# Two column tiles in every block, straight-line engine programs and a PSUM bank for the update products in a graph layer

## The chip, the cores and the metric

The kernel runs on one core of a Trainium2 chip. The metric is device time in microseconds (us) of one execution. Before the change the median of 3 runs is 2003.32 us (1994.57 to 2006.13). The execution that the profiler recorded took 1992.91 us; its span, from the first to the last instruction, is 1990.8 us.

## The reference

The computation is one layer of a graph network, followed by a layer norm. There are 12,500 nodes with 128 features, and 212,500 edges that are sorted by their destination.

```
msg  = relu(concat(x[src], edge_attr) @ W_msg + b_msg)         # one row per edge
mean = segment_sum(msg, dst) / max(count(dst), 1)              # one row per node
h    = concat(x, mean) @ W_upd + b_upd
h    = layernorm(h) * gamma + beta
x1   = relu(h + x)
out  = layernorm(x + x1)
```

Everything is float32.

## The kernel before

**Tiling.** The edges are cut into 104 blocks of 16 tiles of 128 edges. Four tiles make a group, so a block has four groups, `s` = 0 to 3. The first half of `W_msg` is applied to all nodes ahead of the blocks: `y = x @ W_msg[0:128] + b_msg` goes to a table `y_rows` in device memory. For each tile GpSimd (POOL) then fetches the 128 rows `y[src]` with one indirect DMA (`gather`, L563) into the buffer `rows`, a ring of 8 groups.

**A group on its way.** TensorE (PE) multiplies the edges of the group by the second half of `W_msg` into a PSUM bank (`edge_products`, L665). VectorE (DVE) adds the gathered rows to it into `msg` (the add, L1086), ScalarE (ACT) applies the relu in place (L483), and PE sums the messages of the group by destination with a one-hot matrix (`sum_group`, L690 for the sums and L694 for the counts), two groups later (`SUM_LAG`). The one-hot of a block is made by one DVE instruction at the block's start (L921). The banks of the edge products are four, one for each `s`; the products of a group wait until the add of the group four before has read its bank.

**Column tiles.** For a few tiles of each block the rows are not gathered. The columns of the transposed x, which lies in SBUF, are copied one by one into `turned_x`, each by an instruction of 128 partitions by 4 bytes whose source address is in a register, and PE multiplies them by the first half of `W_msg` (L667). An even block has 2 such tiles and an odd one 1 (`COLUMN_TILES`). DVE and ACT share the copies (L1029 and L453): during an odd block they copy for the even block behind it, 112 columns on DVE in chunks of 16 and 12 and 144 on ACT in chunks of 20 and 16; during an even block 56 and 72, in one chunk for each `s`. Ahead of each chunk the engine loads as many registers from the column list in SBUF (`load_columns`). SyncE (SP) brings the list of each block there by a DMA of 1 KB (L359). At `s` = 3 of a block both DVE and ACT wait for the list of the block after the next, DVE ahead of its add and ACT ahead of its relu.

**Node updates.** Two blocks behind the edges, one tile of 120 nodes is finished per block. ACT copies a segment of the sums out of PSUM (L463), DVE adds the overflow of the segment before (`first`, L1033, at the end of `s` = 3), PE makes three products (`update_tile`, L703 to L705) straight after the last group of the block, into the segment's own bank, and DVE does the rest in `second` (behind `s` = 0 of the next block), `third` (behind `s` = 2) and `fourth` (behind `s` = 0 of the block after that). ACT takes the two square roots in between (L443). All DVE steps of an update count up one semaphore, `upd_step`.

**Order.** Each engine has its own program, in which the order is written out by hand; engines meet by semaphores. SP's queue is in order too: for each block `fetch` issues the edge load (1 MB, L366), the store of a finished node tile (L330), the two loads of a node tile (L326, L327; they wait for the x buffer, that is for step 9 of an update, L1001 in `third`) and then the column list (L359). Blocks 6 to 101 are run by a loop of 24 rounds with four blocks in the body (`QUADS`, `QUAD`) on SP, ACT, PE and DVE; the waits in it compare with values computed from the loop's register. POOL's program has no loop. Blocks 0 to 5 and 102 to 103 stand outside the loop.

Of the kernel before, what the change touches and what calls it, by code (L numbers as in the profile page):

```python
# [46 lines left out]
COLUMN_TILES = (2, 1)  # L47
# [3 lines left out]
DVE_CHUNKS = (((16, 12),) * 4, ((16,), (16,), (12,), (12,)))  # L51
ACT_CHUNKS = (((20, 16),) * 4, ((20,), (20,), (16,), (16,)))
# [5 lines left out]
QUAD = 4  # L58
SUM_LAG = 2

# [24 lines left out]
def graph_layer(nc, xT, x_rows, edgesT, src_tiles, dst_tiles, dst_rows, w_msg, b_msg, w_upd, b_upd, gamma, beta,  # L85
# [11 lines left out]
    assert (NB - 2 - LISTED) % QUAD == 0 and LISTED % 2 == 0  # L97
# [8 lines left out]
    with ExitStack() as ctx:  # L106
# [45 lines left out]
        hid = sb("hid", [P, 1, F])  # L152
# [101 lines left out]
        upd_step = sem("upd_step")  # L254
# [27 lines left out]
        STEPS = 11  # L282
        X_READ = 9
        QUADS = (NB - 2 - LISTED) // QUAD
        UPDATES = NB - LAG + 1

# [14 lines left out]
        def block_of(i, half):  # L301
            return 2 * i + half
# [30 lines left out]
        def _(sp):  # L333
# [27 lines left out]
            def fetch(i, half, stores=True, loads_again=True, lists=True):  # L361

                b = block_of(i, half)

                sp.wait_ge(z_ready, GROUPS * (b - 2) + GROUPS)
                sp.dma_start(edge_buf[:, half, :], edgesT[bass.ds(b, 1), :, :].rearrange("a p n -> p (a n)"))\  # L366
                  .then_inc(edges_in[half], 16)
                if stores:

                    sp.wait_ge(upd_step, STEPS * (b - 4))  # L370
                    node_store(sp, b - 5, 1 - half, out_stored[1 - half])
                if loads_again:

                    sp.wait_ge(upd_step, STEPS * (b - 4) + X_READ)
                node_load(sp, b - 2, half, node_in[half])
                if lists:

                    blocks_copied = i + half - LISTED // 2
                    sp.wait_ge(dve_columns[1 - half], DVE_PARTS[1 - half] * blocks_copied + 1)
                    sp.wait_ge(act_columns[1 - half], ACT_PARTS[1 - half] * blocks_copied + 1)  # L380
                    column_list(b + 1, 1 - half)

            fetch(1, 0, stores=False, loads_again=False, lists=False)
            fetch(1, 1, stores=False, loads_again=False, lists=False)
            fetch(2, 0, stores=False, lists=False)
# [4 lines left out]
            fetch(2, 1, lists=False)  # L390
            with sp.Fori(0, QUADS) as k:
                for q in range(QUAD):
                    fetch(LISTED // 2 + 2 * k + q // 2, q % 2)
            fetch(NB // 2 - 1, 0)
            fetch(NB // 2 - 1, 1, lists=False)

            t0 = NB - LAG
            sp.dma_start(x_last[0:NT, :, :], x_rows[t0 * NT:NTILES * NT, :].rearrange("(t p) f -> p t f", p=NT))\
              .then_inc(last_in, 16)

            for t in (t0 - 3, t0 - 2, t0 - 1):
                sp.wait_ge(upd_step, STEPS * (t + 1))
                node_store(sp, t, t % 2, out_stored[t % 2])
            sp.wait_ge(upd_step, STEPS * UPDATES)
# [7 lines left out]
            with sp.If(broken != 0):  # L412
                sp.nop().then_inc(g_stored, 16)
                with sp.Fori(0, NB) as b:

                    sp.wait_ge(g_start, 1)
                    sp.wait_ge(g_z, GROUPS * b + 1)
                    sp.dma_start(edge_buf[:, 0, :], edgesT[b, :, :]).then_inc(g_edges_in, 16)
                with sp.Fori(0, NTILES) as t:
                    node_load(sp, t, 0, g_node_in)  # L420

                    sp.wait_ge(upd_step, STEPS * (t + UPDATES + 1))
                    node_store(sp, t, 0, g_stored)
                sp.wait_ge(g_stored, 16 * NTILES + 16)
# [4 lines left out]
        def _(act):  # L429
# [27 lines left out]
            def copy_segment(i, half, bank):  # L457

                n = block_of(i, half) - LAG
                act.wait_ge(sums_ready, GROUPS * (n + 1) + GROUPS)  # L460
                if not (isinstance(n, int) and n == 0):
                    act.wait_ge(roll_done, n)
                act.activation(seg_sums[:, half, :, :].rearrange("p a n -> p (a n)"), banks[:, bank, 0:2 * SEG], ACT.Copy)\  # L463
                   .then_inc(seg_copied, 1)

            def relu(i, half, updates=True, roots=True, ahead=False, listed=False, bank=None):
                b = block_of(i, half)
                slot = 1 - half
                at = ACT_FIRST[slot]
                if ahead:  # L470
                    values = load_columns(slot, at, ACT_CHUNKS[slot][0][0])
                for s in range(GROUPS):
                    chunks, following = chunks_of(ACT_CHUNKS[slot], s)
                    for k in range(len(chunks) if ahead else 1):
# [3 lines left out]
                        if k == 0:  # L478

                            if s == GROUPS - 1 and listed:  # L480
                                act.wait_ge(columns_in[half], 16 * (i + 2 - LISTED // 2))
                            act.wait_ge(added[GROUPS * half + s], i + 1)
# [3 lines left out]
                    if s == 2 and updates:  # L486
                        copy_segment(i, half, bank)
                    if s in (1, 3) and roots:
                        square_root(b - LAG - 1, s // 2)
# [14 lines left out]
            relu(0, 0, updates=False, roots=False)  # L504
# [13 lines left out]
            relu(0, 1, updates=False, roots=False)  # L518
            relu(1, 0, roots=False, bank=seg_bank(0))
            relu(1, 1, bank=seg_bank(1))  # L520
            relu(2, 0, listed=True, bank=seg_bank(2))
            for half in range(2):
                act.nop().then_inc(act_columns[half], 1)
            relu(2, 1, ahead=True, listed=True, bank=seg_bank(3))
            with act.Fori(0, QUADS) as k:
                for q in range(QUAD):
                    relu(LISTED // 2 + 2 * k + q // 2, q % 2, ahead=True, listed=True, bank=seg_bank(LISTED + q - LAG))
            relu(NB // 2 - 1, 0, bank=seg_bank(NB - 2 - LAG))
            relu(NB // 2 - 1, 1, bank=seg_bank(NB - 1 - LAG))
            square_root(UPDATES - 2, 0)  # L530
            act.wait_ge(sums_ready, NS)
            act.activation(seg_last[:, 0:2, :, :].rearrange("p t a n -> p t (a n)"),
                           banks[:, seg_bank(NB - LAG):seg_bank(NB - LAG) + 2, 0:2 * SEG], ACT.Copy).then_inc(last_copied, 1)
            square_root(UPDATES - 2, 1)
# [18 lines left out]
        def _(pool):  # L553
# [13 lines left out]
            def gather_block(b):  # L567


                for s in range(GROUPS):  # L570
                    slot = GROUPS * (b % 2) + s
                    tiles = tiles_with_edges(GROUPS * b + s)
                    if s == GROUPS - 1:
                        tiles = min(tiles, GROUP - COLUMN_TILES[b % 2])

                    pool.wait_ge(added[slot], b // 2)
                    for j in range(tiles):
# [53 lines left out]
        def _(pe):  # L631
# [24 lines left out]
            def edge_products(s, edges, early=None, turned=None, column_tiles=0):  # L656


                for j in range(GROUP):
# [4 lines left out]
                    z = zp[:, s, j * F:(j + 1) * F]  # L664
# [43 lines left out]
            def update_tile(n, half, bank, landed_at):  # L708
                pe.wait_ge(node_in[half], landed_at)
                update(n, products_of(bank), lambda _: xT_buf[:, half, :],  # L710
                       lambda _: seg_sums[:, half, 0, 0:NT], lambda _: seg_sums[:, half, 1, 0:NT])
# [11 lines left out]
            for i in range(YGROUPS // YRING - 2, YGROUPS // YRING):  # L723
                for k in range(YRING):
                    y_products(i, k)
                    group = early_after(i, k)
                    if group is not None:
                        pe.wait_ge(edges_in[0], 16)
                        pe.wait_ge(turned_back, group + 1)
                        edge_products(group, edge_buf[:, 0, :], early=group).then_inc(z_ready, 1)  # L730
# [13 lines left out]
            def run_block(i, half, early=False, updates=True, turned=False, bank=None, zeroed=None):  # L744
                b = block_of(i, half)
                block_places = load_places(GROUPS * b - SUM_LAG, GROUPS)
                for s in range(GROUPS):
                    group = GROUPS * b + s
                    if s == 0:
                        pe.wait_ge(edges_in[half], 16 * (i + 1))  # L750
# [4 lines left out]
                    if turned and s == GROUPS - 1:  # L755

                        pe.wait_ge(dve_columns[half], DVE_PARTS[half] * (i - LISTED // 2 + 1) + 1)
                        pe.wait_ge(act_columns[half], ACT_PARTS[half] * (i - LISTED // 2 + 1) + 1)
                    edge_products(s, edge_buf[:, half, :], early=group if early else None,
                                  turned=turned_x[:, half, :] if turned else None, column_tiles=COLUMN_TILES[half]).then_inc(z_ready, 1)  # L760
                    if s == SUM_LAG:
                        pe.wait_ge(onehot_ready, b + 1)

                        pe.wait_ge(seg_zeroed, SEGMENTS if zeroed is not None else b + SEGMENTS - 2)
                    sum_group(group - SUM_LAG, (s - SUM_LAG) % GROUPS, half if s >= SUM_LAG else 1 - half, block_places[s])
                    if s == GROUPS - 1 and updates:
                        if early:
                            pe.wait_ge(consts_in, 16 * 4)
                        update_tile(b - LAG, half, bank, 32 * i)

            run_block(0, 1, early=True, updates=False, zeroed=SEGMENTS)
            run_block(1, 0, early=True, bank=seg_bank(0), zeroed=SEGMENTS)
            run_block(1, 1, bank=seg_bank(1))
            pe.wait_ge(column_f_made, 1)
            for c in range(MOST_TILES):
# [492 lines left out]
```

## Time and profile before

| what | value |
|---|---|
| median of 3 runs | 2003.32 us (1994.57 to 2006.13) |
| profiled execution | 1992.91 us, span 1990.8 us |
| PE busy | 77% |
| PE weight load busy | 73% |
| DVE busy | 71% |
| ACT busy | 69% |
| POOL busy | 74% |
| mean granted TensorE clock | 0.664 of full speed |

No engine is above 77% busy. Busy shares leave out what an engine's sequencer does by itself: loads of registers, waits and branches. Where an engine idles for such a thing, the views say "issue". The work of the 104 blocks lies between about 66 and 1968 us of the span; before it come the y table and the preparation of the lists, behind it the last node tiles.

### The profile page before, as it was taken

How to read it: one execution, taken by the hardware profiler on the slowest of the kernel's cores; microseconds unless marked ns; L12 is line 12 of the kernel's file. 1: busy time of each engine (PE TensorE's matmuls, PEld its weight loads, DVE VectorE, ACT ScalarE, POOL GpSimd, SP SyncE). 2: the span in 40 equal slices, each digit the busy share in tenths (PEclk: the TensorE clock that was granted, in tenths of full speed). 3: DMA queues.
4: the chain of work that ended last, by engine and by line, in shares of the span. 5: the costliest groups of instructions: out<-in, count | busy, mean ns of one | idle time of the engine just before them, and what ended most of it. 6: DMA issues, size and time to landing. Idle time of an engine off the chain costs nothing. (4 is left out here: it accounts for less than half of the span.)

```text
span 1990.8 us, 51237 instructions
## 1 busy us (share of the span) xinstructions
PE 1525.1 (77%) x9590; PEld 1455.0 (73%) x9591; DVE 1417.5 (71%) x10523; ACT 1376.6 (69%) x11251; POOL 1472.4 (74%) x1526
## 2 busy tenths in 40 slices
PE   6978778778778778778767878778768767678776
PEld 5977677777777767768767878767767767677776
DVE  4477767767767767767767767777767777777775
ACT  0267777777777777777777777777777777777772
POOL 7677777777777777777777777777777777777770
PEclk7976666666666666665667565666766767766666
DMA  9744334343343343343343343343343443433430
GB/s 289 239 141 127 104 127 126 104 126 126 106 126 120 110 127 110 120 126 107 123 126 120 110 127 103 126 127 105 126 126 103 127 126 104 126 119 108 126 118 28
DMA packets 126055, 247.19 MB, mean 124 GB/s; under 512 B 45273, under 2 KB 84500, under 8 KB 112324
## 3 DMA queue, kind: packets, MB, share of 16 engines
q1 hardware_dynamic: 75339, 141.70, 21.6%
q0 software_dynamic: 48480, 99.38, 17.3%
q10 hardware_dynamic: 1921, 3.43, 0.6%
q14 instruction: 303, 2.48, 0.4%
q8 instruction: 12, 0.20, 0.0%
HBM read 231.27 MB, written 13.12 MB: 123 GB/s over the span
## 5 line engine op out<-in xcount | busy, mean ns | idle before, releaser
L563 POOL DMA_INDIRECT rows<-y_rows,src_idx x1419 | 1376.4, 970 | 436.5 <-issue 431.3
L453 ACT ACTIVATE acc<-acc 128x4 uint8 x10512 | 1062.7, 190 | 192.4 <-issue 188.0
L665 PE MATMUL banks<-wm,edge_buf 128*128 128x128 f32 x3328 | 721.9, 378 | 1.0 <-DVE acc L1121 1.0
L1029 DVE COPY acc<-acc 128x4 uint8 x8176 | 646.1, 195 | 44.3 <-issue 44.1
L690 PEld LDWEIGHTS banks<-acc,msg 128*128 128x128 f32 x3328 | 598.0, 269 | 71.7 <-issue 71.3
L690 PE MATMUL banks<-acc,msg 128*128 128x48 f32 x3328 | 591.8, 338 | 62.9 <-DVE banks L928 59.0
L665 PEld LDWEIGHTS banks<-wm,edge_buf 128*128 128x128 f32 x3328 | 613.9, 273 | 18.7 <-issue 1.2
L483 ACT ACTIVATE msg<-msg 128x512 f32<-128x512 f32 x416 | 258.9, 622 | 289.2 <-DVE msg L1086 255.1
L1086 DVE TENSOR_TENSOR msg<-banks,rows 128x512 f32<-128x512 f32 x404 | 276.5, 685 | 233.5 <-DMA acc<-columns_of_blocks 130.0
L703 PE MATMUL banks<-wu,xT_buf 128*120 128x128 f32 x204 | 66.7, 422 | 364.7 <-DVE acc L1033 364.4
L703 PEld LDWEIGHTS banks<-wu,xT_buf 128*120 128x120 f32 x204 | 41.1, 254 | 375.1 <-issue 319.7
L921 DVE TENSOR_TENSOR acc<-iota_f,dst_rel 128x768 f32<-128x768 f32 x104 | 99.3, 955 | 85.2 <-issue 84.7
L694 PE MATMUL banks<-acc,ones 128*32 128x48 bf16 x1664 | 128.6, 202 | 0.0
L694 PEld LDWEIGHTS banks<-acc,ones 128*32 128x32 bf16 x1664 | 76.8, 103 | 29.6
L443 ACT ACTIVATE stdev<-moments,eps 120x1 f32<-120x1 f32 (+1 forms) x206 | 59.0, 287 | 54.2 <-issue 38.7
L964 DVE RECIPROCAL rstd<-stdev 120x1 f32<-120x1 f32 (+1 forms) x206 | 33.7, 163 | 88.2 <-issue 83.6
L667 PE MATMUL banks<-wm,acc 128*128 128x128 f32 x292 | 89.6, 409 | 0.0
L667 PEld LDWEIGHTS banks<-wm,acc 128*128 128x128 f32 x292 | 76.8, 321 | 0.0
L953 DVE BATCH_NORM_STATS2 stats<-hid 120x6 f32<-120x128 f32 x204 | 60.0, 294 | 7.0
L463 ACT ACTIVATE acc<-banks 128x336 f32<-128x336 f32 x102 | 45.3, 444 | 25.5 <-issue 14.7
L563 POOL DMA_INDIRECT rows<-y_rows,first_idx x48 | 48.5, 1010 | 19.2 <-issue 19.2
L704 PE MATMUL banks<-wu,acc 128*120 128x128 f32 x210 | 57.0, 367 | 0.0
(91 smaller groups left out, 723.4 us busy)
## 6 DMA issues: line engine op xcount, KB each, us to landing
edge_buf<-edgesT SPq DMA_DIRECT2D x104, 1024.0 KB
rows<-y_rows,src_idx POOLq DMA_INDIRECT x1419
acc<-xT SPq DMA_DIRECT2D x25, 256.0 KB, 5.7
y_rows<-acc SPq DMA_DIRECT2D x25, 256.0 KB, 4.8
xT_buf<-xT SPq DMA_DIRECT2D x102, 60.0 KB
x_buf<-x_rows SPq DMA_DIRECT2D x102, 60.0 KB
out<-out_buf SPq DMA_DIRECT2D x102, 60.0 KB
acc<-columns_of_blocks SPq DMA_DIRECT2D x98, 1.0 KB
```

Of the source, the lines that this page charges most:

```text
L453: ins = act.activation(x_bytes[:, 4 * to:4 * to + 4], x_bytes[:, bass.ds(value - COLUMN_BASE, 4)], ACT.Copy)
L483: act.activation(msg[:, s, :], msg[:, s, :], ACT.Relu).then_inc(relu_done, 1)
L563: pool.indirect_dma_start(into[:, j * F:(j + 1) * F], None, table, bass.IndirectOffsetOnAxis(ap=indices[:, tile:tile + 1].bitcast(U32), ax ...
L665: last = pe.matmul(z, edges[:, tile * P:(tile + 1) * P], wm[:, 1, :], start=True, stop=x_cols is None)
L667: last = pe.matmul(z, x_cols, wm[:, 0, :], start=False, stop=True)
L690: pe.matmul(seg_places[:, bass.ds(place, WINDOW)], msg[:, s, j * F:(j + 1) * F], onehot[:, half, GROUP * s + j, :], start=False, stop=(j = ...
L694: last = pe.matmul(seg_places[0:COUNTED, bass.ds(place + SEG, WINDOW)], ones[:, 0:COUNTED], onehot[:, half, GROUP * s + j, :].bitcast(BF16 ...
L703: pe.matmul(own, x_t(t), wu[:, 0, :], start=True, stop=True, skip_group_check=True)
L921: dve.tensor_tensor(onehot[:, half, :, :], iota_f[:, 0:WINDOW].unsqueeze(1).to_broadcast([P, TILES, WINDOW]), dst_rel[:, b, :, :].rearrang ...
L953: ins = dve.bn_stats(stats[0:NT, which, t, :], r[:, t, :])
L1029: ins = dve.tensor_copy(x_bytes[:, 4 * to:4 * to + 4], x_bytes[:, bass.ds(value - COLUMN_BASE, 4)])
L1086: dve.tensor_tensor(msg[:, s, :], zp[:, s, :], rows[:, slot, :], ALU.add)\
```

## The change

- `COLUMN_TILES` becomes (2, 2): every block from 6 to 102 has two column tiles, and DVE and ACT copy 112 and 144 columns in each block from 5 to 101. The odd blocks from 7 to 101 gather 14 tiles in place of 15.
- The loops over blocks on SP, ACT, PE and DVE are gone. The blocks are written out, and every wait compares with a constant.
- In `fetch` the column list comes straight behind the edge load. It waits until DVE and ACT have copied from the list in the same slot.
- The edge products have three banks (`ZRING`) and the products of the update a bank of their own (`PRODUCTS` = 3). PE makes them at `s` = 1 of the next block, not at the end of `s` = 3.
- On DVE the overflow is added and the segment zeroed at `s` = 3, `second` comes at `s` = 2 of the next block, `third` at `s` = 1 and `fourth` at `s` = 3 of the block after that. ACT takes the second root at `s` = 2 and the first at `s` = 3. The scratch `hid` has two buffers, and three semaphores stand in place of `upd_step`.

```diff
-COLUMN_TILES = (2, 1)
+COLUMN_TILES = (2, 2)
...
-DVE_CHUNKS = (((16, 12),) * 4, ((16,), (16,), (12,), (12,)))
-ACT_CHUNKS = (((20, 16),) * 4, ((20,), (20,), (16,), (16,)))
+DVE_CHUNKS = (((16, 12),) * 4,) * 2
+ACT_CHUNKS = (((20, 16),) * 4,) * 2
...
-QUAD = 4
 SUM_LAG = 2
+ZRING = 3
+PRODUCTS = 3
...
+            def fetch(b):
                 sp.wait_ge(z_ready, GROUPS * (b - 2) + GROUPS)
+                sp.dma_start(edge_buf[:, b % 2, :], edgesT[b, :, :]).then_inc(edges_in[b % 2], 16)
+                if b >= LISTED and has_columns(b + 1):
+                    if has_columns(b - 1):
+                        sp.wait_ge(dve_columns[(b - 1) % 2], DVE_PARTS[(b - 1) % 2] * column_blocks(b - 1))
+                        sp.wait_ge(act_columns[(b - 1) % 2], ACT_PARTS[(b - 1) % 2] * column_blocks(b - 1))
+                    column_list(b + 1, (b + 1) % 2)
+                if b >= 6:
+                    sp.wait_ge(fourth_step, FOURTH * (b - 5))
+                    node_store(sp, b - 6, b % 2, out_stored[b % 2])
+                if b >= 3:
+                    load_node(b - 3)
+            def load_node(t):
+                if t >= 2:
+                    sp.wait_ge(third_step, THIRD * (t - 1))
+                node_load(sp, t, t % 2, node_in[t % 2])
...
             # ACT, relu(b), behind the group s
+                    if s == 2 and b >= LAG:
+                        copy_segment(b - LAG)
+                    if s == 2 and b >= LAG + 2:
+                        square_root(b - LAG - 2, 1)
+                    if s == 3 and b >= LAG + 1:
+                        square_root(b - LAG - 1, 0)
...
             # PE, run_block(b)
-                    pe.wait_ge(added[GROUPS * (1 - half) + s], i + half)
+                    pe.wait_ge(added[(group - ZRING) % RING], (group - ZRING) // RING + 1)
...
-                    if s == GROUPS - 1 and updates:
-                        update_tile(b - LAG, half, bank, 32 * i)
+                    if s == 1 and b >= LAG + 1:
+                        update_tile(b - LAG - 1)
...
             # DVE, run_block(b), behind the group s
-                    if s == 0 and b0 >= 4:
-                            fourth(out_stored[half], 16 * (i - 2))
-                    if s == 0 and b0 >= 3:
-                        second(node_in[1 - half], 32 * at_stats)
-                    if s == 2 and b0 >= 3:
-                        third()
-                    if s == 3 and b0 >= 2:
-                        first()
+                    if s == 1 and b >= LAG + 2:
+                        third(b - LAG - 2)
+                    if s == 2 and b >= LAG + 1:
+                        second(b - LAG - 1)
+                    if s == 3 and b >= LAG:
+                        roll(b - LAG)
+                        if b <= NB - SEGMENTS + LAG:
+                            zero_segments(seg_bank(b - LAG) - 4, seg_bank(b - LAG) - 3)
+                    if s == 3 and b >= LAG + 2:
+                        fourth(b - LAG - 2)
...
-            with dve.Fori(0, QUADS) as k:
-                for q in range(QUAD):
-                    run_block(LISTED // 2 + 2 * k + q // 2, q % 2, ahead=True, listed=True, residue=LISTED + q)
+            for b in range(LISTED, NB):
+                run_block(b)
+            third(UPDATES - 3)
+            second(UPDATES - 2)
+            fourth(UPDATES - 3)
...
+            roll_last().then_inc(roll_done, 1)
+            third(UPDATES - 2)
+            second_last, third_last, fourth_last = update_steps(
+                UPDATES - 1, REST, 0, x_last, xbeta_last, hid_last, hid_last, last_stats, 1,
+                xb_free=THIRD * (UPDATES - 1))
+            second_last(last_in, 16)
+            fourth(UPDATES - 2)
+            third_last()
+            fourth_last()
```

## Rows read from the trace of the kernel before

**Rows 1.** Timeline of POOL (start us, duration us, operation, idle before): its last gather.
```profile
1943.34 0.94 POOL L563 DMA_INDIRECT rows<-y_rows,src_idx  x1 [0.30 <-issue]
```

**Rows 2.** Timeline of DVE: one-hots of blocks 5 and 102, last add.
```profile
119.61 0.95 DVE L921 TENSOR_TENSOR acc<-iota_f,dst_rel 128x768 f32<-128x768 f32 x1
...
1941.28 0.94 DVE L921 TENSOR_TENSOR acc<-iota_f,dst_rel 128x768 f32<-128x768 f32 x1
...
1966.97 0.69 DVE L1086 TENSOR_TENSOR msg<-banks,rows 128x512 f32<-128x512 f32 x1
```

**Rows 3.** Waits of DVE, 119.6 to 1941.3 us (total us, times, longest us).
```profile
DVE msg L1086 <- DMA acc<-columns_of_blocks: 130.0, 92, 2.0
DVE acc L921 <- issue: 84.7, 23, 4.0
DVE msg L1086 <- PE banks L665: 84.5, 62, 1.5
...
DVE acc L1029 <- issue: 44.1, 170, 0.5
```

**Rows 4.** Waits of PE in the same window.
```profile
PE banks L703 <- DVE acc L1033: 356.1, 88, 9.0
```

**Rows 5.** Blocks 52 and 53: PE, PEld, DVE, ACT, POOL busy; clock, DMA share, GB/s.
```profile
1002.40:1019.70 17.30, 17.06 (x90) 16.56 (x90) 11.69 (x80) 11.37 (x95) 13.16 (x14) 0.52 0.31 94
1019.70:1039.90 20.20, 10.82 (x93) 10.05 (x90) 15.86 (x135) 16.73 (x140) 15.32 (x17) 0.74 0.46 143
```

**Rows 6.** Timeline of DVE: block 53's end, one-hots of blocks 54 and 55.
```profile
1034.28 0.29 DVE L1001 SCALAR_TENSOR_TENSOR hid<-hid,x_buf 120x128 f32<-120x128 f32 x1
...
1037.70 0.69 DVE L1086 TENSOR_TENSOR msg<-banks,rows 128x512 f32<-128x512 f32 x1 [1.37 <-DMA acc<-columns_of_blocks]
...
1043.19 0.96 DVE L921 TENSOR_TENSOR acc<-iota_f,dst_rel 128x768 f32<-128x768 f32 x1 [3.46 <-issue]
...
1057.51 0.95 DVE L921 TENSOR_TENSOR acc<-iota_f,dst_rel 128x768 f32<-128x768 f32 x1
```

**Rows 7.** Timeline of SP in block 53.
```profile
1034.73 0.36 SPq L326 DMA_DIRECT2D xT_buf<-xT  x1
...
1035.94 0.23 SPq L359 DMA_DIRECT2D acc<-columns_of_blocks  x1
```

**Rows 8.** Groups of instructions, 119.6 to 1941.3 us: xcount | busy us, mean ns | idle.
```profile
L453 ACT ACTIVATE acc<-acc 128x4 uint8 x10498 | 1061.4, 190 | 192.4 <-issue 188.0
...
L1029 DVE COPY acc<-acc 128x4 uint8 x8176 | 646.1, 195 | 44.3 <-issue 44.1
```

**Rows 9.** Waits of ACT, 119.6 to 1941.3 us.
```profile
ACT msg L483 <- DVE msg L1086: 223.3, 186, 2.5
ACT acc L453 <- issue: 188.0, 253, 4.1
ACT stdev L443 <- issue: 38.7, 97, 0.6
ACT acc L463 <- issue: 14.7, 49, 0.3
```

**Rows 10.** Timeline of ACT: the loop's end, then parts of block 55.
```profile
1044.49 2.01 ACT L453 ACTIVATE acc<-acc 128x4 uint8 x20 [3.10 <-issue]
...
1063.47 2.02 ACT L453 ACTIVATE acc<-acc 128x4 uint8 x20 [0.17 <-issue]
...
1067.50 1.63 ACT L453 ACTIVATE acc<-acc 128x4 uint8 x16 [0.44 <-issue]
...
1069.60 2.00 ACT L453 ACTIVATE acc<-acc 128x4 uint8 x20
1071.51 0.61 ACT L483 ACTIVATE msg<-msg 128x512 f32<-128x512 f32 x1
...
1073.95 0.45 ACT L463 ACTIVATE acc<-banks 128x336 f32<-128x336 f32 x1 [0.31 <-issue]
```

**Rows 11.** Timeline of PE: the first of the last node products.
```profile
1974.98 0.78 PE L703 MATMUL banks<-wu,acc 128*120 128x128 f32 x2 [3.77 <-DVE acc L1033]
```

More of the change, by code:

```diff
@@ L455, in copy_columns, with copy_segment, relu @@
                 ins.then_inc(act_columns[slot], 1)
[L457 to L468, printed above, removed]
+            def copy_segment(t):
+                act.wait_ge(sums_ready, GROUPS * (t + 1) + GROUPS)
+                if t > 0:
+                    act.wait_ge(roll_done, t)
+                act.activation(seg_sums[:, t % 2, :, :].rearrange("p a n -> p (a n)"), banks[:, seg_bank(t), 0:2 * SEG],
+                               ACT.Copy).then_inc(seg_copied, 1)
+            def relu(b):
+                slot = (b + 1) % 2
                 at = ACT_FIRST[slot]
+                ahead = has_columns(b + 1)
                 if ahead:
@@ L516, in _ @@
             act.dma_start(beta_b[:, :], beta.partition_broadcast(P)).then_inc(consts_in, 16)
[L518 to L530, printed above, removed]
+            for b in range(1, NB):
+                relu(b)
+            square_root(UPDATES - 3, 1)
             act.wait_ge(sums_ready, NS)
@@ L706, in update, with update_tile @@
                 last.then_inc(h_ready, 1)
[L708 to L711, printed above, removed]
+            def update_tile(t):
+                pe.wait_ge(node_in[t % 2], 32 * (t // 2 + 1))
+                if t == 0:
+                    pe.wait_ge(consts_in, 16 * 4)
+                else:
+                    pe.wait_ge(second_step, SECOND * t)
+                update(t, products_of(PRODUCTS), lambda _: xT_buf[:, t % 2, :],
+                       lambda _: seg_sums[:, t % 2, 0, 0:NT], lambda _: seg_sums[:, t % 2, 1, 0:NT])
             for k in range(YRING):
@@ L759, in run_block @@
-                    edge_products(s, edge_buf[:, half, :], early=group if early else None,
-                                  turned=turned_x[:, half, :] if turned else None, column_tiles=COLUMN_TILES[half]).then_inc(z_ready, 1)
+                    turned = None
+                    if has_columns(b) and s == GROUPS - 1:
+                        pe.wait_ge(dve_columns[half], DVE_PARTS[half] * column_blocks(b))
+                        pe.wait_ge(act_columns[half], ACT_PARTS[half] * column_blocks(b))
+                        turned = turned_x[:, half, :]
@@ L771, in _ @@
-            run_block(0, 1, early=True, updates=False, zeroed=SEGMENTS)
-            run_block(1, 0, early=True, bank=seg_bank(0), zeroed=SEGMENTS)
-            run_block(1, 1, bank=seg_bank(1))
+                    if s == 1 and b >= LAG + 1:
+                        update_tile(b - LAG - 1)
+            for b in range(1, FIRST):
+                run_block(b)
             pe.wait_ge(column_f_made, 1)
+            pe.wait_ge(second_step, SECOND)
             for c in range(MOST_TILES):
-                last = pe.matmul(banks[0:NB, c, 0:P], column_f[:, c, :], ident[:, :], start=True, stop=True,
-                                 skip_group_check=True)
+                last = pe.matmul(banks[0:NB, PRODUCTS, c * P:(c + 1) * P], column_f[:, c, :], ident[:, :],
+                                 start=True, stop=True, skip_group_check=True)
@@ L963, in invert @@
                     dve.wait_ge(sqrt_done, 2 * n + which + 1)
-                    did(dve.reciprocal(rstd[0:NT, which, 0:tiles], stdev[0:NT, which, 0:tiles]))
-                def first():
-                    roll().then_inc(roll_done, 1)
+                    return dve.reciprocal(rstd[0:NT, which, 0:tiles], stdev[0:NT, which, 0:tiles])
                 def second(landed, landed_at):
+                    did, wait = followed(second_step, SECOND * n)
                     dve.wait_ge(landed, landed_at)
+                    if xb_free is not None:
+                        dve.wait_ge(third_step, xb_free)
                     did(dve.tensor_tensor(xb, x_t, each_row(beta_b), ALU.add))
@@ L984, in second @@
                     did(ins)
+                    wait()
                     moments_of(0)
-                    if zeroed is not None:
-                        zero_segments(zeroed, zeroed + 1)
                 def third():
-                    invert(0)
+                    did, wait = followed(third_step, THIRD * n)
+                    did(invert(0))
                     for t in range(tiles):
@@ L1001, in third @@
                     did(dve.scalar_tensor_tensor(r, r, 0.0, x_t, ALU.max, ALU.add))
+                    wait()
+                    if not (isinstance(n, int) and n == 0):
+                        dve.wait_ge(fourth_step, FOURTH * n)
                     moments_of(1)
                 def fourth(stored=None, stored_at=0):
-                    invert(1)
+                    did, wait = followed(fourth_step, FOURTH * n)
+                    did(invert(1))
                     wait()
@@ L1060, in run_block @@
                     group = GROUPS * b + s
-                    slot = GROUPS * half + s
+                    slot = group % RING
                     chunks, following = chunks_of(DVE_CHUNKS[slot_next], s)
@@ L1113, in _ @@
             zero_segments(2, SEGMENTS)
-            run_block(0, 1, early=True)
-            run_block(1, 0, early=True)
+            for b in range(1, EARLY_BLOCKS):
+                run_block(b)
             dve.wait_ge(src_in, 16)
```

280 lines of the change are left out of this document (115 added, 165 removed).

## The prediction

> **What bounds the kernel now.** I start with the page. No engine is above 77% busy, so either something unseen takes the rest or the engines wait for one another in turns. The first suspect is POOL, which issues one gather after another: a gather with the idle time before it takes 0.94 + 0.30 = 1.24 us [rows 1], and 14.5 of them make 18.0 us a block. The timeline of DVE clears it. From the one-hot of block 5 to that of block 102, 97 blocks take 1941.28 - 119.61 = 1821.7 us, or 18.78 us each [rows 2], and POOL's last gather starts 23.6 us ahead of the last add [rows 1, 2]. The rows lie ready long before DVE wants them. I count the work in this window from here on; 49.5 us of the span come behind it and 119.6 us ahead.
>
> Next, the waits in the window. DVE waits at its add for PE's products (84.5 us) and for the column list (130.0 us in 92 waits, 1.41 us each), and stands still for 84.7 us in 23 pieces at a one-hot, with "issue" as the cause, which is the end of the loop's body [rows 3]. PE waits 356.1 us at the first node product for DVE's L1033 [rows 4]. That wait heads PE's queue at the end of a block, so the next block's edge products stand behind it. The table by stretches shows what follows. In block 52 PE is busy 17.06 of 17.3 us at a granted clock of 0.52, practically the 1.2 GHz level, and DVE waits for it; in block 53, with 112 column copies on DVE, the clock is 0.74 and PE idles half of the time while DVE is busy 15.86 of 20.2 us [rows 5]. So even blocks are set by PE at its low clock after a pause, and odd ones by DVE with ACT close behind. Uneven work makes each engine wait in turn.
>
> The wait for the list is a matter of SP's queue. In block 53 L1001 of `third` runs at 1034.28, the node load that waited for it is issued at 1034.73 and the list behind it at 1035.94, and the add goes at 1037.70, after 1.37 us idle [rows 6, 7].
>
> **Column list first.** The list is then released by copies of the block before, at about the start of the block at whose `s` = 3 it is wanted. Some 12 us remain where 1.8 are needed (1035.94 to 1037.70) [rows 6, 7]. All 130.0 us of that wait go. Behind the list in SP's queue now stand the store and the node loads. They are released by `third` at `s` = 1, a whole block before PE uses the tile, so they may come 2 us later. The added wait holds nothing else, since the edge load of the next block is released only at the end of the block.
>
> **Node update moved.** At `s` = 1 PE finds L1033 and the earlier `second` done, so the 356.1 us of PE's wait go, and with them PE's late start: the 84.5 us that DVE waited for PE. What PE waits for next is the relu of the group two before. With three banks in place of four it may run at most three groups ahead of DVE's add; a group takes DVE about 4.6 us (18.4 / 4) and PE 17.3 / 4 = 4.3 us at the low clock, so the third bank more or less costs nothing (bounds 0 and 0.3 us a block).
>
> **DVE's own time.** 1821.7 - 130.0 - 84.5 - 84.7 = 1522.5 us is what DVE needs for its present work [rows 2, 3]. It gets 56 more copies in each of 48 blocks: 2688 copies at 646.1 / 8176 = 0.079 us are 212.4 us [rows 8]. Four more chunks a block bring four more register loads; such a gap is 44.1 / 170 = 0.26 us [rows 3], so 48 x 4 x 0.26 = 50 us at most, none at least. I take 40, near the rows. Sum: 1775 us, 18.3 us a block (bounds 1735 and 1785).
>
> **ACT's own time.** 1821.7 - 223.3 us of waits for DVE - 23 x 3.10 at the loop's end = 1527.1 us [rows 2, 9, 10]. 72 more copies in 48 blocks are 3456. Twenty copies and no gap take 1071.51 - 1069.60 = 1.91 us, 0.0955 each; by busy time it is 1061.4 / 10498 = 0.101 [rows 8, 10]. I take 0.098: 339 us. In the 1527.1 us lie gaps of 188.0 - 71.3 + 38.7 + 14.7 = 170.1 us for loading registers [rows 9]. They are open when ACT has waited for DVE before (0.44 us at 1067.50) and mostly closed when its queue is full: then only the gap for the next 20 registers shows, 0.17 and 0.31 us, mean 0.24 [rows 10]. With ACT always at work I put four of these in a block, 97 x 4 x 0.24 = 93 us, for the 170.1. Sum: 1527.1 + 339 - 170.1 + 93 = 1789 us, 18.4 a block. The bounds are 1687 (0.0955 and no gap) and 1876 (0.101 and all gaps open).
>
> **Together.** DVE and ACT now want the same: 1775 and 1789. DVE at `s` = 3 needs a root that ACT takes at `s` = 2, which leaves ACT some 4 us to be late, enough for the unevenness inside a block. I take the larger, 1789. PE at the low clock would need 97 x 17.3 = 1678 us, POOL 97 x 14 x 1.24 = 1684; neither binds. So the 48 gathers saved (60 us of POOL) are worth nothing now; they only keep POOL out of the way at the new pace. The window becomes 33 us shorter.
>
> **The loops.** The stall of 3.46 us is followed by a block of only 14.3 us (1043.19 to 1057.51), 3.0 us shorter than block 52 [rows 5, 6], because PE catches up meanwhile. So the stalls cost little today. With 112 copies in every block nothing would give them back: kept, they would put some 85 us on the path. The page "Runtime: NRT & Kernel Launch" of the Trainium skill (Instruction fetch mechanics) says that a taken branch out of the fetched window makes the sequencer wait for a fetch, while straight code is fetched ahead. The stall row agrees with the first half; by the rule alone one would book 84.7 us as gain, which the 14.3 us block denies.
>
> **Ends of the span.** Behind the window, PE enters block 102 level with DVE, not a block's start late; its first group and node products there, about 4 us at the low clock, lie ahead. After the last add one `third` more stands in line (about 1.7 us), but one `third` and one `fourth` move beside PE's last node products, for which DVE had nothing else to do [rows 11]. I take -4 us (bounds -9 and +3). Ahead of the window I take 0 (bounds -2 and +2): the early blocks issue the same work.
>
> **Sum.** -33 - 4 = -37 us. Against the profiled execution that is 1992.9 - 37 = 1956 us. The median of the runs shown is 10.4 us above that execution; I put the difference onto the median: 2003.3 - 37 = 1966 us.
>
> **Rivals.**
> A: DVE sets the pace with no new gaps, and ACT with all its gaps closed is below it: 1735 us in the window, -87, and -4: 1912 on the median. For it: constants save computing of wait values. Against: the copies of DVE need their registers loaded, and the 0.26 us gaps are everywhere. A half-way case, both at 18.1 us a block (1756), is 1934.
> B: the coupling eats the gain. DVE waits for ACT's root at `s` = 3 and ACT for DVE's add, so that each opens the other's gaps: some 0.4 us a block above 18.4, 1825 us and no change, 2003. For it: four engines within 1 us a block of each other. Against: the slack of 4 us.
> C, slower: ACT keeps all its gaps. Its time is then 1876 us, 19.3 a block, 54 us more than before, less 4 at the end: 2053. It decides once ACT needs more than 1822 + 4 = 1826 us, that is, once more than 130 of the 170.1 us of gaps stay open. Half of what lies between (1850) gives 2027. For it: an odd block shows ACT with 16.73 us busy of 20.2, and 0.44 us opens after every wait. Against: a gap opens only where ACT had time left, and an engine that sets the pace has none.
> D, the unrolled code isn't fetched fast enough, and stalls come at other places: 48 x 3.46 would be 166 us, 2132. Against: the four-block body runs without a stall inside, and the blocks outside the loop too.
>
> **Chances.** Forecast (18.2 to 18.65 us a block, 1942 to 1986) 0.52; A with its half-way case 0.19; B (1986 to 2016) 0.15; C 0.12; D 0.02. Holding the time 8 times in 10 takes A's half-way case and most of B in: 1928 to 2008; C and D and the far end of A are left out. A measurement of this kernel can tell about 0.5%, 10 us, from no change. Faster by over that (below 1993): 0.52, 0.19 and a third of B, 0.76. Within it: 0.11. Slower: 0.13.
>
> **What would show it.** In the profile after, the waits of DVE for the column list must be gone, and those at the one-hot for issue. PE's wait for L1033 must be gone, with many short waits for the relu in its place. The one-hots must come evenly, 18.4 us apart, and ACT's busy share must be above 80% (before 69%), DVE's as well. POOL must begin to wait for adds, as it is 1 us a block faster than the rest. The forecast is wrong if the add still waits for PE, or if the gaps of ACT at L453 sum to over 130 us.

## The result, and the profile after

The changed kernel takes 1891.26 us (median; 1889.24 to 1892.62), the kernel before beside it 1998.94 us. The ratio is 0.947 with a 95% interval of 0.941 to 0.953. The forecast was 1966 us with a range of 1928 to 2008: faster, but the gain is 108 us, not 37. The profiled execution has a span of 1890.8 us, 100.0 less than before.

From the one-hot of block 5 to that of block 102 the time is 1836.46 - 116.91 = 1719.6 us, 17.73 us a block, where it was 1821.7 [rows 2]. So 102.1 us come from this window. Ahead of it 2.7 us are gained, behind it 4.8 us are lost (54.3 in place of 49.5).

Stretches of the kernel after: start and end, length, then busy time of PE, PE's weight loads, DVE, ACT and POOL, then the granted clock, the DMA share and GB/s.

```profile
1006.60:1024.20 17.60, 14.68 (x90) 13.79 (x90) 15.81 (x136) 16.88 (x152) 13.34 (x15) 0.69 0.41 125
116.90:1836.50 1719.60, 1465.06 (x8746) 1371.89 (x8745) 1527.51 (x13001) 1642.35 (x14630) 1305.51 (x1360) 0.67 0.39 124
```

The blocks no longer take turns. In one block ACT is busy 16.88 of 17.6 us and DVE 15.81, and PE is busy 14.68 us, with short pauses. Before, a block with PE at the bound and one with PE half idle followed each other [rows 5].

Waits of the kernel after between 116.9 and 1836.5 us (total us, times, longest us):

```profile
PE banks L688 <- ACT msg L491: 252.4, 192, 2.7
DVE acc L1053 <- issue: 51.4, 146, 0.7
DVE xbeta L976 <- issue: 42.3, 94, 0.8
ACT acc L462 <- issue: 41.4, 207, 1.1
DVE rstd L967 <- issue: 37.2, 95, 0.8
ACT acc L471 <- issue: 24.1, 96, 0.5
DVE msg L1093 <- DMA rows<-y_rows,src_idx: 3.8, 8, 1.2
```

All three great waits of DVE are gone: for the list, for PE's products, and at the one-hot for issue [rows 3]. PE's wait for the overflow add [rows 4] has turned into 192 short waits for the relu, at most 2.7 us long, as forecast. The gaps of ACT sum to 66 us, while 170 were there before [rows 9]. What the table does not show is who sets the pace, since nobody waits for long. The chain that ended last tells it: the profile follows it back from the last instruction, at each step to what released it. POOL and the gap of 0.30 us before each gather ("issue") hold 95% of it.

```profile
POOL 72%; issue 23%; PE 2%; DVE 1%; DMA 1%; ACT 0%; POOLq 0%; SPq 0%; DVEq 0%
```

The timeline of POOL and the adds of DVE in one block agree.

POOL and then DVE after, the third group of a block (start us, duration us):

```profile
1013.71 0.95 POOL L564 DMA_INDIRECT rows<-y_rows,src_idx  x1 [0.30 <-issue]
...
1016.47 0.68 DVE L1093 TENSOR_TENSOR msg<-banks,rows 128x512 f32<-128x512 f32 x1
```

The gather of 1013.71 is the last of that group. It ends at 1014.66, and the add follows 1.81 us later. In blocks 8 to 101 this distance is 1.8 to 3.4 us at `s` = 2 (median 2.3), from the first to the last. Before, it grew from 4 to nearly 30 us, by some 0.25 us a block: POOL's mean spacing of 1.278 us makes 18.5 us for 14.5 gathers, where the blocks took 18.78. So after the change rows are used as they land: POOL issues its 1371 gathers without a pause (idle before each at most 0.3 us), and 14 of them at the mean spacing of 1.265 us are 17.71 us, the period of a block. ACT's busy share of 89% is the highest, and yet POOL with 75% sets the pace, as its gap before each gather is not counted as busy.

### The profile page after: what moved, and what is told of

It reads as the page before. It is cut to its first block, busy times and chain, and to the rows that moved or that the text cites. A ratio compares the mean times of both kernels' runs of the same rounds, so it can differ in the third digit from the quotient of the medians.

```text
span 1890.8 us, 53685 instructions
## 1 busy us (share of the span) xinstructions
PE 1588.4 (84%) x9686; PEld 1487.2 (79%) x9686; DVE 1611.1 (85%) x13211; ACT 1676.7 (89%) x14707; POOL 1411.4 (75%) x1478
## 4 chain that ended last, share of the span: by engine, by line
POOL 72%; issue 23%; PE 2%; DVE 1%; DMA 1%; ACT 0%; POOLq 0%; SPq 0%; DVEq 0%
POOL rows L564 72%; PE banks L639 1%; DMA acc<-xT 1%; DVE acc L838 0%; PE banks L650 0%; PE banks L688 0%; PE banks L665 0%; PE banks L663 0%; DMA rows<-y_rows,src_idx 0%; DMA y_rows<-acc 0%; PE banks L701 0%; DVE most L854 0%; DVE least L852 0%; ACT rows L447 0%; PE banks L702 0%
## 5 line engine op out<-in xcount | busy, mean ns | idle before, releaser
L564 POOL DMA_INDIRECT rows<-y_rows,src_idx x1371 | 1316.9, 961 | 417.7 <-issue 417.7
L462 ACT ACTIVATE acc<-acc 128x4 uint8 x13968 | 1408.1, 190 | 51.0 <-issue 41.4
L1053 DVE COPY acc<-acc 128x4 uint8 x10864 | 889.3, 195 | 53.7 <-issue 51.4
L688 PE MATMUL banks<-acc,msg 128*128 128x48 f32 x3328 | 630.7, 351 | 263.6 <-ACT msg L491 262.3
L663 PE MATMUL banks<-wm,edge_buf 128*128 128x128 f32 x3328 | 700.8, 366 | 1.0 <-DVE acc L1123 1.0
L663 PEld LDWEIGHTS banks<-wm,edge_buf 128*128 128x128 f32 x3328 | 595.9, 263 | 17.5 <-issue 1.2
L665 PE MATMUL banks<-wm,acc 128*128 128x128 f32 x388 | 105.9, 369 | 0.0
L923 DVE TENSOR_TENSOR acc<-iota_f,dst_rel 128x768 f32<-128x768 f32 x104 | 98.9, 951 | 0.1
L665 PEld LDWEIGHTS banks<-wm,acc 128*128 128x128 f32 x388 | 90.1, 285 | 0.0
L701 PE MATMUL banks<-wu,xT_buf 128*120 128x128 f32 x204 | 78.6, 488 | 0.0
L976 DVE TENSOR_TENSOR xbeta<-x_buf,beta_b 120x128 f32<-120x128 f32 x102 | 30.1, 295 | 42.7 <-issue 42.3
```

The source lines that it names most:

```text
L462: ins = act.activation(x_bytes[:, 4 * to:4 * to + 4], x_bytes[:, bass.ds(value - COLUMN_BASE, 4)], ACT.Copy)
L564: pool.indirect_dma_start(into[:, j * F:(j + 1) * F], None, table, bass.IndirectOffsetOnAxis(ap=indices[:, tile:tile + 1].bitcast(U32), ax ...
L663: last = pe.matmul(z, edges[:, tile * P:(tile + 1) * P], wm[:, 1, :], start=True, stop=x_cols is None)
L665: last = pe.matmul(z, x_cols, wm[:, 0, :], start=False, stop=True)
L688: pe.matmul(seg_places[:, bass.ds(place, WINDOW)], msg[:, s, j * F:(j + 1) * F], onehot[:, half, GROUP * s + j, :], start=False, stop=(j = ...
L701: pe.matmul(own, x_t(t), wu[:, 0, :], start=True, stop=True, skip_group_check=True)
```

## The experiments

**A ladder from the kernel before.** Three edits of the kernel before were run alone and together.

```diff
# e1: on SP, ACT, PE and DVE
-with dve.Fori(0, QUADS) as k:
+for k in range(QUADS):
# e2: fetch(), the list ahead of the store and the node loads
+                if lists:
+                    ... column_list(b + 1, 1 - half)
                 if stores:
# e3: both; e4: both, and
-COLUMN_TILES = (2, 1)
+COLUMN_TILES = (2, 2)
```

> The kernel before with the four block loops written out and nothing else changed. Theory 'stalls hidden' (my prediction): the 85 us of one-hot stalls go, but PE, which catches up during them today, is waited for in their place, so the time falls by 0 to 15 us, to 1985 to 2000. Rival 'stalls paid': computing wait values and refetching the loop body cost DVE and ACT on the path, and the time falls by 50 to 85 us, to 1915 to 1950.

Measured: 1986.3 us against 1996.9 (ratio 0.995, 0.993 to 0.998). The size is the forecast's, but PE's catching up is not what limits the gain. In this run, as in e2 and e3, the chain that ended last has POOL with 72% and issue with 23%, the same shares as after the change. POOL never pauses for more than 0.32 us, the last gather of a group at `s` = 2 ends 2.9 us ahead of its add (median; 18.9 before), and 14.5 gathers at this run's mean spacing of 1.285 us are 18.6 us, its period of a block. So POOL's floor, just below the kernel before, cut the gain off at 11 us. What the loops would cost there without that floor is not shown.

> The kernel before with the column list ahead of the store and the node loads in SP's queue. Theory 'list wait paid in the blocks that DVE sets': the odd blocks get 1.4 us shorter, the even ones are set by PE at its low clock and hardly change, so about half of 130 us comes back: 1930 to 1950. Rival 'given back': DVE then waits for PE's products instead, and the time falls by less than 20 us.

Measured: 1963.5 us (0.984, 0.982 to 0.987), 33 us less. A quarter of the wait of 130 us comes back; in the window from 140 to 1700 us DVE waits 116.5 us for PE's products, where it was 73.4. What stops it there is POOL again (chain as in e1), at a mean spacing of 1.268 us in place of 1.285, since fewer gathers are stretched (39 over 1.2 us behind 170 us of the span, 74 in e1; what stretches them comes below).

> Both edits of the two runs above on the kernel before. If POOL is the floor of the kernel with (2, 1) column tiles, the window of 97 blocks cannot fall below 97 x 14.5 x 1.25 = 1758 us, and the time ends near 1935 to 1945 whatever the engines could do. If DVE or PE set it, the two gains add up or overlap: 1925 to 1990.

Measured: 1974.0 us (0.990, 0.987 to 0.993). The two gains don't add up: it is slower than the list alone. At `s` = 2 the last gather of the group ends 2.3 us ahead of its add here (median of blocks 8 to 101), as in the changed kernel, and DVE waits 122.9 us for gathered rows. With one column tile in odd blocks POOL is the floor once the rest is quick, and its mean spacing was 1.279 us against 1.268 in the run before, with 63 stretched gathers against 39. So the first three rungs say how near POOL's floor was, and not what each edit takes off the other engines.

> As the run before, with two column tiles in every block. What it then lacks of the changed kernel is the move of the update, its own bank and the three banks. If that move is what frees PE's late start, this run stays at 18.5 us a block or more, 1950 and above; if the move is worth little, it comes within 15 us of 1891.

Measured: 2029.8 us (1.018, 1.014 to 1.022), slower than before: 19.11 us a block. Without the moved update the second column tile costs 56 us. The timeline of this run at the start of a block shows why. DVE:

```profile
1002.38 0.24 DVE L1033 TENSOR_TENSOR acc<-acc 128x96 f32<-128x96 f32 x1
1002.55 0.95 DVE L921 TENSOR_TENSOR acc<-iota_f,dst_rel 128x768 f32<-128x768 f32 x1
1003.42 1.22 DVE L1029 COPY acc<-acc 128x4 uint8 x16
1006.16 0.69 DVE L1086 TENSOR_TENSOR msg<-banks,rows 128x512 f32<-128x512 f32 x1 [1.52 <-issue]
```

PE:

```profile
1002.77 0.75 PE L703 MATMUL banks<-wu,xT_buf 128*120 128x128 f32 x2 [2.44 <-DVE acc L1033]
...
1004.01 2.06 PE L665 MATMUL banks<-wm,edge_buf 128*128 128x128 f32 x8
```

PE may begin the node products only after DVE's overflow add, and the first edge products of the block stand behind them. DVE has one one-hot and 16 copies to do meanwhile, and then waits 1.52 us for products that end at 1006.07. The view names the cause "issue"; the times of PE name it better. This comes in nearly every block (82 waits, 110.5 us between 140 and 1700 us).

**The update's place alone.** In the changed kernel PE makes the node products behind the last group again.

```diff
-                    if s == 1 and b >= LAG + 1:
+                    if s == 1 and b in (LAG + 1, LAG + 2):
                         update_tile(b - LAG - 1)
+                    if s == GROUPS - 1 and b >= LAG + 2:
+                        update_tile(b - LAG)
```

> The changed kernel with PE's node products put back behind the last group of a block (for the tile two blocks behind, as before; its own bank, three banks, DVE's and ACT's order, list first and two tiles stay). Theory 'the place of the update frees PE': PE waits at L701 for DVE's overflow add at the end of each block again, DVE then waits for the next block's products, and most of the 139 us between the ladder's last run (2030) and after (1891) come back: 1980 to 2030. Rival 'the own bank and the spread order on DVE and ACT do it': at most 30 us more, 1895 to 1920.

Measured: 2009.7 us (1.005, 1.002 to 1.008), 118 us above the changed kernel, by this one edit. The rest of the 139 us between e4 and after, some 20, belongs to the own bank, the order of DVE's and ACT's steps and what else differs.

Waits of this run between 140 and 1700 us:

```profile
PE banks L701 <- DVE acc L1058: 266.5, 82, 7.6
POOL rows L564 <- DVE msg L1094: 95.4, 60, 2.2
ACT acc L462 <- issue: 95.2, 326, 0.5
DVE acc L1054 <- issue: 77.1, 237, 0.8
DVE msg L1094 <- issue: 47.0, 88, 1.0
```

PE's wait at the end of a block is back, DVE's at the add with it, the gaps for registers are open again on both engines, and it is POOL that waits for the others.

**The loops with two tiles.** As e4, but with the loops.

> The kernel before with its loops, the list first and two column tiles in every block: it differs from the ladder's last run (2030) in the loops alone. My prediction said that the loops' stalls, nearly free before, would be paid in full once DVE and ACT copy in every block: 85 us more, 2115. Rival 'PE's and DVE's waits still take turns and hide them': within 20 us of 2030.

Measured: 2141.4 us (1.071, 1.064 to 1.077), 112 us above e4. Writing out the loops is worth 11 us on the kernel before, where POOL's floor stops it, and 112 with 112 and 144 copies in each block and 14 gathers. In this run's window DVE stands still for 96.7 us in 21 pieces at the one-hot behind the end of the loop's body. Whether the branch or the computed wait values make these pauses, no run separates.

**The list's place with all else changed.**

```diff
                 if b >= 3:
                     load_node(b - 3)
+                if b >= LISTED and has_columns(b + 1):
+                    ... column_list(b + 1, (b + 1) % 2)
```

> The changed kernel with the column list issued behind the store and the node loads again. These are now released by work at s = 1, a block after the edge load, so the list arrives before s = 3 or just about. If it arrives in time, no change (1891, within 8 us). If the wait is back at 1.4 us a block and POOL's lead of 2 us cannot hide it, up to 130 us more.

Measured: 1892.6 us (0.947, 0.940 to 0.953), no change. The two node loads are issued at 1008.03 and 1008.42 and the list at 1008.95, and the add at `s` = 3 comes at 1014.86. With `third` at `s` = 1 the list is in time from either place.

**Which engine sets the pace after.** One size of the changed kernel at a time.

```diff
# e5
-COLUMN_TILES = (2, 2)
+COLUMN_TILES = (2, 1)
# e6: 13 gathers in a block
+            if b >= LISTED and s == 0:
+                return tiles - 1
# e7: lighter copies on DVE and ACT
-                for e, value in enumerate(values):
+                for e, value in enumerate(values[:len(values) - 4] if b >= LISTED + 1 else values):
# e8: e6 and e7; e12: e6 and e7 on ACT alone; e14: e6 and e7 on DVE alone
```

> The changed kernel with one column tile in odd blocks again, all else as after: 48 more gathers, 2688 and 3456 fewer copies on DVE and ACT. Theory POOL (gathers set the pace of the changed kernel): 48 x 1.265 = 61 us more, 1952. Theory ACT (ACT's own work of 1720 us sets it): ACT gets lighter in every second block, and the time falls or stays, 1860 to 1895.

> The changed kernel with one gather fewer in each block from 6 on (the first group of a block has three gathered tiles and a stale one, so the output is not the reference's). Theory POOL: the pace falls until DVE or ACT set it, by up to 1.25 us a block, 97 x 1.25 = 121 us at most. Theory ACT: no change, 1891, as ACT's 17.7 us a block stay. A fall of 5 to 30 us would say that both stood at nearly the same pace.

> The changed kernel with 4 copies fewer in each chunk on DVE and on ACT from block 7 on (32 fewer a block on each engine, stale columns in their place, so the output is not the reference's). Theory POOL: at most 25 us less, what is left is 97 x 14 x 1.248 = 1695 us of gathers in the window. Theory ACT: 32 x 0.0865 = 2.8 us a block less for ACT, 2.3 for DVE, so 100 us or more less until POOL's 17.5 us a block stop it at 1865.

> Both of the runs above together. Theory POOL: 13 x 1.25 = 16.25 us a block, 97 x 1.25 = 120 us below 1891, about 1770, if PE at its low clock (17.3 us a block) lets it; if PE binds, 1850. Theory ACT: the same end, but then the run with lighter copies alone has moved as well.

> The changed kernel with 13 gathers a block and 4 copies fewer in each chunk on ACT alone (output not the reference's). With 13 gathers the time was 1876 and ACT idled least. Theory ACT next: with ACT 2.8 us a block lighter the pace falls to that of DVE, whose own work I now put at 17.3 to 17.6 us a block: 1845 to 1875. Rival: PE or DVE is already the pace at 1876, and nothing moves.

> The changed kernel with 13 gathers a block and 4 copies fewer in each chunk on DVE alone (output not the reference's). Theory ACT next: ACT's own work sets 1876 with 13 gathers, so lighter DVE changes nothing: 1865 to 1880. Rival: DVE shares the pace and the time falls by over 15 us.

| run | gathers a block | copies | us, median | us a block in the window |
|---|---|---|---|---|
| after | 14 | all | 1891.3 | 17.73 |
| e5 | 14 and 15 | fewer in even blocks | 1958.2 | 18.41 |
| e6 | 13 | all | 1875.5 | 17.63 |
| e7 | 14 | lighter on both | 1886.9 | 17.70 |
| e8 | 13 | lighter on both | 1775.5 | 16.52 |
| e12 | 13 | lighter on ACT | 1843.9 | 17.38 |
| e14 | 13 | lighter on DVE | 1875.2 | 17.65 |

Lighter copies alone give 4 us, so neither DVE nor ACT is the pace after. One gather fewer gives 16 us and no more, since ACT comes next: in that run the chain that ended last is ACT's:

```profile
ACT 83%; issue 5%; ACTq 4%; PE 4%; POOL 2%; DVE 1%; DMA 1%; SPq 0%; DVEq 0%
```

and its only idle time between 140 and 1700 us is this:

```profile
ACT acc L464 <- issue: 32.6, 177, 0.5
ACT acc L473 <- issue: 21.4, 88, 0.5
```

Lighter copies on DVE then change nothing (e14), on ACT they give 32 us more (e12, where DVE holds 75% of the chain), on both and with 13 gathers it is 116 us (e8), and there POOL is the pace again (70% of the chain; 13 x 1.27 us are the 16.5 of a block). So POOL's gathers set 17.7 us a block, ACT stands at 17.6 and DVE at about 17.4. In e5 DVE waits 228.7 us for gathered rows, and 48 more gathers cost 67 us.

**What stretches a gather.** In e7 27 gathers behind 170 us of the span take over 1.2 us where 0.94 is usual. One of them, POOL first and then DVE:

```profile
1004.04 1.64 POOL L564 DMA_INDIRECT rows<-y_rows,src_idx  x1 [0.30 <-issue]
...
1003.92 0.95 DVE L923 TENSOR_TENSOR acc<-iota_f,dst_rel 128x768 f32<-128x768 f32 x1
```

The gather that begins inside a one-hot of DVE is 0.7 us longer. The kernel after shows how the two meet: 77 gathers behind 170 us begin inside a one-hot, and all but 4 that begin close to its end are stretched and end 0.81 to 0.82 us behind it, while of the 88 already under way when a one-hot begins none takes over 1.1 us. The test is e7 without one-hots from block 8 on:

```diff
+                if b > LISTED + 1:
+                    dve.nop().then_inc(onehot_ready, 1)
+                    return
                 dve.tensor_tensor(onehot[:, b % 2, :, :],
```

> The run with lighter copies (1887, set by POOL with DVE and ACT below it) without DVE's one-hots from block 8 on (a stale one-hot is used, so the output is not the reference's). Every gather of over 1.2 us in the traces overlaps with a one-hot of DVE. Theory 'the one-hot stretches the gather': no stretched gathers are left, 1.250 us each, and the time falls by 10 to 25 us. Rival 'coincidence' (queue or memory stretches them): no change in the gathers and in the time.

Measured: 1871.8 us, 15 us less than e7, and no gather over 1.1 us is left. The same gathers, by number and by duration (ns, min, median and max), in e7:

```profile
L564 POOL DMA_INDIRECT rows<-y_rows,src_idx x1338: 940/944/1718, 169.8 to 1859.2; - x192
```

and without the one-hots:

```profile
L564 POOL DMA_INDIRECT rows<-y_rows,src_idx x1337: 940/944/1096, 169.2 to 1842.1; - x191
```

## Why the prediction was wrong in size

**The step that failed is "I take the larger, 1789", with "neither binds" for POOL: the own work of the engines, taken one by one.** The forecast took out of the window what DVE waited for (299.2 us) and put in what the edits add; it came to 1789 us for ACT, 1775 for DVE and 1684 for POOL, and chose ACT. Measured is 1720, set by POOL, which was said not to bind. All three terms were mis-sized:

- *ACT, 1789.* With 13 gathers ACT alone set the pace, and the window took 1710 us. The 3456 added copies made ACT's busy time grow from 1343.6 to 1642.35 us, 0.086 us each, not 0.098. That is 40 us. One copy follows another after 0.095 us in both kernels; the rest is in the tails of instructions. Behind the last copy of a chunk an instruction of another kind began 0.448 us later before and begins 0.095 later now (medians), so tails that ran out into a pause now lie under the next instruction. Idle time that is no wait for DVE or PE came to 75 us in place of the 93 summed (18 us), and 10.8 us of waits for PE had been left in ACT's own time.
- *DVE, 1775.* With lighter copies on ACT and 13 gathers the window took 1686 us. The 2688 copies cost 1527.5 - 1333.6 = 194 us in place of 212, and the 40 us of new gaps did not come: without its waits DVE idled 189 us before and 186 after. With ACT lighter (e12) DVE's idle time fell to 167 us and its busy time to 1519, which are the other 31 us; so a part of the 127.7 us of "issue" at L964 and L1029, taken for its own work, was waiting.
- *POOL, 1684.* The 1.24 us came from a single gather [rows 1]. The median spacing is 1.25, and stretched gathers raise the mean to 1.265: 1718 us. This was the term that the end hung on. "So the 48 gathers saved are worth nothing now" was read from the state before, where rows lay ready for 20 us. But that lead had been gathered at some 0.25 us a block, with POOL at 18.5 us a block (1.278 x 14.5) and not 18.0. They are worth 67 us (e5).

**What held.** The cause of the waits and their going: all 130 us for the list, the 84.5 for PE and the 84.7 at the one-hot are gone, and PE's wait of 356 us has turned into short ones for the relu. The node update was held to be what frees PE; e9 says 118 us for it, the largest effect of a single edit. The loops were put at little today and some 85 us once DVE and ACT copy in every block; measured are 11 and 112 us. The 11 are in part luck: the reason given was that PE catches up, and what e1 ran into was POOL's floor. The rule of the page "Runtime: NRT & Kernel Launch" of the Trainium skill on taken branches (Instruction fetch mechanics) agrees with the stalls' place, at the first instruction behind the loop's body, where e10 has its 96.7 us. The third bank cost nothing that can be seen: DVE has no wait for PE after.

**What held only in part.** List first was booked at 130 us of wait. It gives 33 us alone, and nothing with the update moved (e11), as the earlier `third` lets the list through anyway. The evenness of the blocks was right, at 17.7 us, not 18.4. ACT's busy share is 89% and DVE's 85%, over the 80% named. "POOL must begin to wait for adds" was wrong: the others wait for it. Ahead of the window 2.7 us were gained, where 0 was put with bounds of 2. At the end of the span +4.8 us stands against -4: DVE waits 4.2 and 3.5 us for the gathers of the last groups, as they have no lead any more.

**The rivals.** A came nearest, in sign and mechanism (gaps mostly closed), with 1912 as its far end; but no case had POOL as the pace, nor DVE and ACT both at 17.6 or below. B and C didn't come: ACT waits 2.2 us for DVE, and its gaps sum to 66 us. In e9, with the update at the end of the block, ACT's gaps are open again and a block takes 19.0 us, though by PE's and DVE's waits for each other, which neither case named. D didn't come: in the written-out blocks DVE and ACT pause for issue 1.1 us at most at a time.

## What to carry to other kernels

When the pace passes from engine to engine, count each engine's own work at its growth in busy time, not at a group's mean, and put the floor of every engine beside it, from its mean spacing over the whole window and not from one row. A lead of 20 us on a queue says little; how fast it grows says how far the floor is away, here 0.25 us a block. A wait at the head of an in-order queue costs what stands behind it: one update moved by two groups was worth 118 us. With it and the rest of the new order a second column tile went from a loss of 56 us (e3 to e4) to a gain of 67 (e5 to after). An edit's worth is known only with its neighbours: writing out the loops gave 11 or 112 us, and list first 33 or nothing; where a small gain comes back, look whether another engine's floor cut it off.

## What the runs showed of the hardware

GpSimd's indirect gathers are stretched by DVE's one-hot. In the kernel after 33 of the gathers behind 170 us take over 1.2 us (0.94 is usual), and every one of them overlaps with an L923. Without one-hots (e13, beside e7) none is left, the mean spacing falls from 1.264 to 1.252 us, and 15 us come off a kernel that POOL sets. The adds, with one operand in PSUM and one in SBUF, did not do it: of 228 gathers that begin inside one none takes over 0.95 us. Nor did the column copies, though there are eight chunks of them for each one-hot. What is held up begins some 0.13 us behind the gather's start (an estimate: the usual 0.944 less the 0.817 us by which a stretched one ends behind the one-hot). Short instructions of the node update with two inputs in SBUF do the same on their scale (L1006, 0.29 us: 11 of 28 gathers that begin inside it take 0.96 to 1.05 us). The page "SBUF — State Buffer" of the Trainium skill (SBUF: two separate sides) says that VectorE and GpSimd hold a shared pair of ports exclusively, whichever starts first, for VectorE when an instruction runs in a two-port mode or, against a GpSimd operation that reads SBUF, when it has two inputs in SBUF. The one-hot has two inputs in SBUF, and the gather reads its row numbers (`src_idx`) there; e13 agrees for GpSimd's side, and so do the 88 gathers that had started first. For VectorE's side no delay is seen: the one-hots of the kernel after that begin while a gather is under way take 0.945 to 0.974 us, and the others 0.95.

A second point: what the views call "issue" can be a wait for another engine, as the 1.52 us before the add in e4. It is settled by the other engine's timeline.
